# Gram matrices kept on chip for the chunk inverses, and a gate set-up placed four steps later, in a delta-rule layer with expert routing

### Which function is being tuned?

```python
q, k, v = (silu(conv4(h @ W)) for W in (Wq, Wk, Wv))   # per head, 64 wide
beta = sigmoid(h @ Wb)
q, k = l2norm(q), l2norm(k)
# chunks of 32 tokens, for each batch and head
A = -tril((k * beta) @ k.T, -1)
T = solve_triangular(eye - A, eye)                     # the inverse of a chunk
u, w = T @ (v * beta), T @ (k * beta)
for each chunk i:                                      # recurrence over 64 chunks
    u_i = u[i] - w[i] @ S
    o_i = q[i] @ S + tril(q[i] @ k[i].T) @ u_i
    S = S + k[i].T @ u_i
branches = [fir3(v), fir31(v), o, v]
gate_w = softmax(gelu(features(h, branches) @ W1 + b1) @ W2 + b2)   # then a floor, and renormalised
o = rmsnorm(sum(gate_w[i] * branches[i])) @ Wo
```

### What was edited?

The inverse's array `tinv` is now allocated ahead of `projections`. There SyncE, one window after a Gram store, loads that window's matrices back into `tinv`: 512 tokens fill eight partitions. The next stage no longer loads `gram_d`. Its SyncE waits for beta's loads before the first window load, and its ScalarE takes the root of the key norms ahead of the sigmoid. In `delta_gate_mix` the constants are made at step `BEHIND`, which is 6, instead of step 2.

```diff
 def projections(K):
+        s_gl = p.dma(WINS)
+            def chunks_back(t):
+                landed(sp, s_gro, t)
+                rows = WIN // (2 * CH)
+                src = K.gram_d[t * WIN:(t + 1) * WIN].rearrange("(p c i) h j -> p c (i h j)", p=rows, i=4)
+                dst = K.tinv[t * rows:(t + 1) * rows, :, :, :, :].rearrange("p u c h i -> p (u c h i)")
+                sp.dma_start(dst.rearrange("p (c x) -> p c x", x=4 * H * CH), src).then_inc(s_gl.sem, 16)
...
             for u in range(WINS + 4):
+                if (t := turn(u, 4, WINS)) is not None:
+                    chunks_back(t)
...
+            sp.wait_ge(s_gl.sem, s_gl.at(WINS - 1))
 def long_fir_and_inverses(K):
-        tinv = K.sb(st, "tinv", [P, 2, CH, H, CH])
+        tinv = K.tinv
...
+            sp.wait_ge(s_b.sem, s_b.at(0))
             sp.wait_ge(s_vz.sem, s_vz.at(0))
             load_windows(0)
...
         def on_act():
-            act.dma_start(flat, K.gram_d.rearrange("t h j -> (t h j)").rearrange("(p x) -> p x", p=P)).then_inc(s_a.sem, 16)
...
+            act.wait_ge(s_d.sem, s_d.at(0))
+            act.activation(coef[:, :, :], coef[:, :, :], ACT.Sqrt).then_inc(s_sq.sem, 1)
             act.wait_ge(s_b.sem, s_b.at(0))
             act.activation(bs[:, :, :], bs[:, :, :], ACT.Sigmoid).then_inc(s_sg.sem, 1)
-            act.wait_ge(s_d.sem, s_d.at(0))
-            act.activation(coef[:, :, :], coef[:, :, :], ACT.Sqrt).then_inc(s_sq.sem, 1)
...
         def on_dve():
-            dve.wait_ge(s_a.sem, s_a.at(0))
 def delta_gate_mix(K):          # on_dve and on_pe
             for s in range(STEPS):
                 u = s - BEHIND
-                if s == 2:
+                if s == BEHIND:
                     constants()
 def build(nc, a, out):
-        projections(K)
...
-            long_fir_and_inverses(K)
+            with ExitStack() as early:
+                K.tinv = K.sb(early, "tinv", [P, 2, CH, H, CH])
+                projections(K)
+                long_fir_and_inverses(K)
             delta_gate_mix(K)
```

More of the change, by code:

```diff
@@ L655, in long_fir_and_inverses @@
         s_bd = p.ring(NG8, NQ, NB)
-        s_a, s_b, s_sg, s_d, s_sq, s_i = p.dma(), p.dma(1, 2 * H), p.sig(), p.sig(1, 2), p.sig(), p.sig(1, 8)
+        s_b, s_sg, s_d, s_sq, s_i = p.dma(1, 2 * H), p.sig(), p.sig(1, 2), p.sig(), p.sig(1, 8)
         s_q, s_qe, s_qs, s_nr = p.dma(1, B), p.sig(), p.sig(), p.sig(1, 2)
```

### What does the profiler show before the change?

One profiled execution on the slowest core, in us unless ns is written; L12 is line 12 of the kernel. 1 busy time (PEld: TensorE's weight loads), 2 busy tenths in 40 slices (PEclk: granted clock), 3 DMA queues, 4 the chain that ended last, 5 costly groups with the idle time before them and its releaser, 6 DMA issues. The chain is left out here.

```text
span 1965.4 us, 46097 instructions
## 1 busy us (share of the span) xinstructions
PE 1382.1 (70%) x17598; PEld 1004.8 (51%) x17598; DVE 1393.2 (71%) x3157; ACT 1016.3 (52%) x1945; POOL 485.3 (25%) x373
## 2 busy tenths in 40 slices
PE   3688887888028516999999999999998972004950
PEld 2354455555028505766677666676766552003840
DVE  3688888888099932467777777777777756996146
ACT  0567666676013200256777777777778850003740
POOL 0244455445200000002111111111112210005776
PEclk8898888988568755599999999999998955556985
DMA  7344434443996571665555556555534110602776
GB/s 112 102 153 139 142 131 161 161 140 127 163 221 149 147 186 38 163 160 131 144 143 147 146 147 146 147 147 147 147 99 116 51 57 11 214 0 74 193 212 208
DMA packets 459097, 266.55 MB, mean 136 GB/s; under 512 B 237825, under 2 KB 441729, under 8 KB 458369
## 3 DMA queue, kind: packets, MB, share of 16 engines
q1 hardware_dynamic: 425040, 226.62, 43.3%
q0 software_dynamic: 6288, 20.98, 4.0%
q10 hardware_dynamic: 27552, 16.00, 3.7%
HBM read 151.07 MB, written 112.43 MB: 134 GB/s over the span
## 5 line engine op out<-in xcount | busy, mean ns | idle before, releaser
L1060 POOL TENSOR_TENSOR pr<-br,wk 128x1024 f32<-128x1024 f32 x64 | 135.7, 2120 | 761.5 <-DVE two L1311 597.6
L450 DVE SCALAR_TENSOR_TENSOR acc<-proj,cw,acc 128x512 f32<-128x512 f32 x288 | 271.1, 942 | 58.7 <-ACT acc L414 50.7
L517 PE MATMUL pP<-hT,wqkv 128*128 128x512 f32 x384 | 216.8, 694 | 65.1 <-ACT acc L414 50.5
L1859 ACT ACTIVATE hgT<-pT,scT 128x128 f32<-128x128 f32 x128 | 51.3, 453 | 185.6 <-PE pT L1839 185.6
L804 PE MATMUL pf<-vwin,band 128*96 128x88 f32 x512 | 79.3, 334 | 91.7 <-DMA band<-taps_d 91.7
L517 PEld LDWEIGHTS pP<-hT,wqkv 128*128 128x128 f32 x384 | 74.5, 215 | 131.3 <-issue 56.6
L1477 PE MATMUL pM<-bT,w1b 128*128 128x512 f32 x256 | 135.6, 657 | 0.0
L1160 DVE SCALAR_TENSOR_TENSOR xx<-pU,nrk,kv 128x128 f32<-128x128 f32 x256 | 77.4, 344 | 79.7 <-PE pU L1368 75.3
L804 PEld LDWEIGHTS pf<-vwin,band 128*96 128x96 f32 x512 | 78.4, 198 | 92.5 <-issue 48.6
L1368 PEld LDWEIGHTS pU<-state,kq 64*64 64x64 f32 x2048 | 85.0, 148 | 51.7 <-issue 48.5
L1095 ACT ACTIVATE bT<-pX 128x512 f32<-128x512 f32 x128 | 76.4, 597 | 64.7 <-PE pX L1435 64.5
(11 more groups left out here) (252 smaller groups left out, 3626.6 us busy)
## 6 DMA issues: line engine op xcount, KB each, us to landing
qkv_d<-tm SPq DMA_DIRECT2D x48, 512.0 KB, 3.0
qk_d<-sil SPq DMA_DIRECT2D x32, 512.0 KB, 3.7
kv<-qkv_d SPq DMA_DIRECT2D x128, 128.0 KB
br<-qkv_d SPq DMA_DIRECT2D x128, 128.0 KB, 3.0
xw<-in_x SPq DMA_DIRECT2D x16, 512.0 KB, 4.9
hT_d<-hT SPq DMA_DIRECT2D x16, 512.0 KB, 4.3
band<-taps_d SPq DMA_DIRECT2D x128, 64.0 KB, 2.1
qT<-qk_d SPq DMA_DIRECT2D x64, 128.0 KB
```

Source lines behind the costliest of these rows:

```text
L450: dve.scalar_tensor_tensor(acc[:, m % 2, :], proj[:, m, at:at + WIN], cw[:, m, tap:tap + 1], acc[:, m % 2, :], ALU.mult, ALU.add).then_inc ...
L517: i = pe.matmul(pP[:, m % 2, :], wqkv[:, k, m // 2, (m % 2) * P:(m % 2 + 1) * P], hT[:, t % 2, k, :], start=(k == 0), stop=(k == KT - 1))
L1060: pool.tensor_tensor(pr[:, :, :, :, :].rearrange("p k h n d -> p (k h n) d"), groups(t), wk[:, t // GT % 2, t % GT, :, :, :].rearrange("p ...
```

### How long did it take before?

| what | value |
| --- | --- |
| median of 3 runs | 1977.62 us (1974.85 to 1979.06) |
| time of the profiled execution | 1967.17 us |
| its span | 1965.4 us |
| granted TensorE clock, mean | 0.809 |
| busy: PE, DVE, ACT, POOL | 70%, 71%, 52%, 25% |
| DMA in q1, the queues of SyncE | 226.62 MB, 43.3% of 16 engines' span |

### What was predicted before the run?

The prediction took one engine's idle time to carry the end at both touched stage boundaries. Its terms summed as 1977.6 - 6 - 13 + 2 = 1960.6 us, predicted as 1961 us, range 1951 to 1971.

### Did it help?

New time over old: 0.9913, so faster.

The change made the kernel faster: the ratio of its time to the kernel before is 0.9913, with a 95% interval of 0.9892 to 0.9933. In microseconds that is 1959.23 at the median of 18 runs (1946.37 to 1970.12) against 1975.54 at the median of 18 (1964.24 to 1987.15), so some 17 us less (13 to 21 by the interval). The runs of one and the same kernel spread by more than 1%, so a single execution can't carry the comparison: the two profiled ones have spans of 1965.4 and 1961.2 us, only 4.2 us apart. The traces are used for stages, whose lengths repeat better, and the timed runs for the whole.

What follows compares the result with a forecast made beforehand.

Steps and rivals of the forecast that it cites:

- 6 us gained in the stage of the inverses: Stage after the projections: transposed norms come perhaps 5 us earlier, so the gain is 6 us, between 2 and 12.
- 13 in the gate's set-up: Recurrence and gate stage: four further recurrence steps fill the idle wait for weights, gaining 13 us, between 10 and 17.
- 2 lost in the projections: Projections: of sixteen added 256 KB loads only the last, ahead of the query norms' store, can show; taken as 2 us.
- One reading: Recurrence: two steps took about 6 us each, later ones less, so all four are needed to fill the wait.
- the 8 to 14 forecast: Start of the inverses: root at about 528 to 534 us, putting VectorE 8 to 14 us ahead.
- another bound: Stage of the inverses: VectorE then waits for transposed norms, made after four FIR groups and coming perhaps 5 us earlier.
- The forecast's reason: Projections: the last load costs under 1 us at the Gram load's rate, more since it fills only eight partitions.
- strongest way to slower: Projections: eight-partition loads hold back window loads and stores some 2 us in each of 16 windows, 32 us; 1990 us.

### Why was the prediction right?

The forecast was 1961 us, 17 less than before, from three terms: 6 us gained in the stage of the inverses, 13 in the gate's set-up, 2 lost in the projections. Measured were 1959.23 us, a ratio of 0.9913 (0.9892 to 0.9933), which is 17 us less than the 1975.54 us of the kernel before beside it; the forecast counted from 1977.6. The places and the signs of the three terms were right; that their sum fits so closely is partly luck, as the last paragraph of this section shows.

**The main cause is the gate's set-up.** Before, VectorE and TensorE reached it at step 2 and stood still for 11.6 and 13.0 us until the last weights had landed. At step 6 they have done four more recurrence steps first and find the weights there: the clamp has no wait left, TensorE 1.2 us. The forecast was 13 us. The first maximum over the branches came 13.7 us sooner in its stage (98.0 against 111.7 us). The stage as a whole was 11.0 us shorter at the mean of the traces, 908.5 us in three against 919.6 in five, but only 7.8 against the faster three of those five. With this part alone the kernel took 0.993 of the time before (0.9893 to 0.9968), 14 us less. It was right to take only the wait as the gain and not the set-up, which still takes some 18 us. One reading was off without harm: the forecast took later recurrence steps to be shorter than the first two, at 6 us, and held that all four were needed to fill the wait. The four took 28 us, 7.0 each, so by these rows two would have filled the wait; no run tried it.

**The inverses gained 8.4 us, not 6.** The steps were right: without the 4 MB Gram load, and with the window loads held, ScalarE gets past its issues sooner, and the reciprocal comes 11.4 us earlier after the barrier (14.0 against 25.3), inside the 8 to 14 forecast; 4.2 of these are the hold's. It was also right that VectorE would then meet another bound, the transposed norms that TensorE makes behind four groups of the FIR: it waits 3.02 us for them. They came 5.5 us sooner (ready 38.1 us after the barrier against 43.6), as forecast, 5. What was mis-sized is the step from there to the gain: before, VectorE got to them only 2.8 us after they were ready, and this slack adds to the 5.5. Holding the windows for beta did little for the stage, since it delays the norms by 2.6 us; without the hold the stage took 190.5 us against 189.7.

**The term for the added loads, 2 us, is the weak one.** Each trace with loads into eight partitions has the barrier after the projections later, by 8.5 us at the mean (528.4 against 519.9 us). Of these, 5.3 us lie between the issue of the query norms' store and the barrier (21.3 against 16.1 us): the last load stands ahead of that store in SyncE's queue. The other 3.3 us fall earlier, and their cause is open: no compute engine waited there for x or for one of these loads, and TensorE's mean granted clock from 100 to 500 us, 0.88 to 0.89 without the narrow loads and 0.88 to 0.90 with them, doesn't explain them. With the loads added alone to the kernel before, timed runs gave 1.0013 (0.9984 to 1.0043), 3 us more at the middle. The forecast's reason, that a load into eight partitions drains slower, fits: the same bytes spread over 128 added a quarter as much to the engines' time (1.0 against 4.3 us a load, estimated from the queue's share) and left the barrier at 520.1 us. Packet size changed with the partitions, so these runs don't show which of the two it was. Its strongest way to slower, that the loads hold up each of sixteen windows by 2 us, 32 us in all, was not borne out: x landed after 8.9 us instead of 4.8, but in a window of some 27 us, and no compute engine waited for it.

**What stays open.** The stage means add up to 8.5 - 8.4 - 11.0, 11 us less, and the timed runs say 17 (13 to 21). With the timed 3 us for the loads in place of 8.5 the sum is 16. Either ordinary executions pay less for the loads than the profiled ones, or too few traces stand behind the means, two without added loads among them; the kernel before happened to be profiled in an execution 8 us under its median. With the set-up left at step 2, the rest of the change took 0.9949 of the time before (0.9917 to 0.998), 10 us less, where the forecast's other two terms make 4. The runs don't tell these apart, and the close hit of the forecast owes something to errors that cancel: some 2 us too little gained in the inverses, by the stage means 2 us too much in the gate, and between 1 and 6 too little paid for the loads.

### What carries over to other kernels?

When engines stand at a barrier of their own making for weights that SyncE is still issuing, move the set-up behind work that doesn't need it: the gain is about the wait, and the idle time before the first use gives its size; here the lead was 13 us at the first step that used the constants, and 11 at the end of the stage, at the means of the traces. When a load is taken off the front of a stage, ask what the freed engine meets next and how much slack it had there before; gain is the advance of the new bound plus that slack. A load cut up to follow the production order can end up on few partitions: spread it over all if the layout allows, or keep it out of the queue ahead of a store that a barrier waits for. Neither was tried in the changed kernel.

### What did the runs show of the hardware?

A load of 256 KB into eight partitions, in eight packets of 32 KB, added an estimated 4.3 us to all sixteen DMA engines' time, of which 1.8 us were its own packets and the rest other transfers' packets that took longer; spread over 128 partitions, in packets of 2 KB, it added 1.0 us. A small store issued 0.9 us behind the last narrow load was late: the 128 KB of beta landed 11.2 us after their issue in the changed kernel and 2.2 us in the one before, 3.6 us behind the wide load. The narrow load's own packets had ended 5 us before beta landed, so it is not shown what took the rest. The views of the changed kernel, 100 to 530 us:

```profile
q1 hardware_dynamic: 59776, 62.40, 60.2%
...
xw<-in_x SPq DMA_DIRECT2D x12, 512.0 KB, 8.9
...
beta_d<-bT SPq DMA_DIRECT2D x1, 128.0 KB, 11.2
qn_d<-qn SPq DMA_DIRECT2D x1, 128.0 KB, 20.4
```

The store of the query norms, 128 KB in runs of 16 bytes, takes 14 us or more from its issue to the next stage in all eight traces and ends their projections; a 4 MB load took 12.8 us. And the same code, the recurrence and the gate with their set-up at step 2, took from 916.0 to 924.5 us in five traces, a spread of 0.9% that no part of the change explains: three lay within 0.5 us of each other and two within 0.1 us, 8 us above them.
